# Two tile tables, the last sequences' routing between the first feed-forward tiles, and an earlier low part of the weighted sums

## The diff under test

1. The table of tiles is made in two phases. Phase 0 counts the tokens of the first 24 sequences only (`COUNTED`), uses only whole tiles of each bucket, and fills the first `FULL` = (24*256 - 6*127)//128 = 42 tiles. It is cut into six parts on VectorE, two in each of sequences 28, 29 and 30. Phase 1 makes the other tiles from all the tokens, its six parts one behind each of the feed-forward tiles 16 to 21.
2. The first three loads of token numbers and two of rows are issued in the last sequence, behind quarters 1 and 2 of GpSimd.
3. What was left of the routing of sequences 29 to 31 after the loop is put, in pieces, behind the tiles 0 to 16 on each engine (`routing(c)`); its TensorE results go to a free half of bank 7 (`pTail`). TensorE and ScalarE get waits for it.
4. All 69 tiles are written out; there is no hardware loop, and the small GpSimd operations that stood behind waits in the loop (`alone`) are not issued.
5. In quarters 0 and 1 of a sequence `z_low`, the low part of the weighted sums, stands between the two pairs' masking and no longer behind both.
6. In the loop the input transposes go to `pS[1]` and no longer wait for the second pair's masking; the logits' inputs have two buffers.

```diff
@@ VectorE, a sequence
                     mask_and_min(g, 2 * u)
+                    if u < 2 and not is_first(b):
+                        z_low(q - 2)
                     mask_and_min(g + 1, 2 * u + 1)
-                    if u > 1 or not is_first(b):
+                    if u > 1:
                         z_low(q - 2)
                     sums(g, 2 * u)
...
+                    if u % 2 and COUNTED + 4 <= b < COUNTED + 4 + TABLE_PARTS // 2:
+                        table_part(dve, 0, (b - COUNTED - 4) * 2 + u // 2)
@@ VectorE, after the loop
-            sort_groups(dve, NB - 3)
             z_low(NB * QUADS - 1)
-            group_ranks(dve, NB - 3)
             residual(last_b, pQ[0])
-            stats(dve, NB - 1)
...
-            chunk_table(dve)
             ffn_vector(dve)
@@ VectorE, behind the work of each tile
+            def routing(c):
+                if c == 0:
+                    stats(dve, NB - 1)
+                    sort_groups(dve, NB - 3)
+                elif c == 1:
+                    group_ranks(dve, NB - 3)
+                elif c == 2:
+                    largest(dve, NB - 3)
+                elif c == 3:
+                    pick(dve, NB - 3)
+                    sums_of_picks(dve, NB - 3)
...
+                elif c == 10:
+                    pick(dve, NB - 2)
+                    sums_of_picks(dve, NB - 2)
+                    sigmoids(dve, NB - 1)
...
+                elif 16 <= c < 16 + TABLE_PARTS:
+                    table_part(dve, 1, c - 16)
@@ TensorE, a sequence and a tile
-                            pe.wait_ge(s_masked, g * 2 + 4)
-                            input_transposes(pe, b - 2, par)
+                            input_transposes(pe, b - 2, par, pS[1])
...
+            def routing(c):
+                if c == 0:
+                    input_transposes(pe, NB - 2, 0, pTail)
+                elif c == 3:
+                    places_in(pe, NB - 3, 1, pTail)
+                elif c == 4:
+                    input_transposes(pe, NB - 1, 1, pTail)
+                elif c == 5:
+                    logits(pe, NB - 2, pTail[:, 0:KT * E])
+                    logits(pe, NB - 1, pTail[:, KT * E:2 * KT * E])
+                elif c == 10:
+                    places_in(pe, NB - 2, 0, pTail)
+                elif c == 14:
+                    places_in(pe, NB - 1, 1, pTail)
+                    totals(pe, NB, pTail)
@@ GpSimd
+        def first_gathers(pool, step):
+            if step == 0:
...
+                pool.wait_ge(table_made, 1)
+                for c in range(3):
+                    ids_gather(pool, c, c)
+            else:
...
+                for c in range(2):
+                    gather(pool, c, c, 0)
...
+                    if is_last(b) and u in (1, 2):
+                        first_gathers(pool, u - 1)
@@ all engines
         def each_tile(eng, body):
-            for c in range(3):
-                body(c, c, 0)
-            with eng.Fori(0, (NTL - 3) // RING) as i:
-                for k in range(RING):
-                    body(i * RING + (3 + k), (3 + k) % RING, i if k < 3 else i + 1)
+            for c in range(NTL):
+                body(c, c % RING, c // RING)
```

More of the change, by code:

```diff
@@ L48, in adaln_block_kernel @@
     LIST = NTL + 3
+    COUNTED = 24
+    FULL = (COUNTED * S - BUCKETS * (P - 1)) // P
+    PAD = 4
     RECORD = 2 * D + RW + D
@@ L121, in adaln_block_kernel @@
         mod2_bc = sb("mod2_bc", [P, 2, 3 * D])
[L122 to L123 removed]
+        rT = sb("rT", [P, 2, S])
+        sig = sb("sig", [P, 2, KT, E])
         den = sb("den", [P, KT, E])
@@ L154, in adaln_block_kernel @@
         multiples = sb("multiples", [P, NTILE])
+        totals_sb = sb("totals_sb", [P, BUCKETS])
         tiles_of = sb("tiles_of", [P, BUCKETS])
-        ends = sb("ends", [P, BUCKETS])
+        ends = sb("ends", [P, 2, PAD + BUCKETS])
+        used = sb("used", [P, BUCKETS + 1])
+        capped = sb("capped", [P, BUCKETS + 1])
+        delta = sb("delta", [P, BUCKETS])
+        table_sb = sb("table_sb", [P, BUCKETS * NTILE])
+        bucket = sb("bucket", [P, LIST - min(FULL, LIST - FULL)])
+        work = sb("work", [P, 2, LIST - min(FULL, LIST - FULL)])
         iota_c = sb("iota_c", [P, LIST])
@@ L631, in scatter_ids, with totals @@
                                         ids_u[:, par, k:k + 1], None).then_inc(ids_out[par], 16)
[L633 to L637, removed]
+        TOTALS = slice(KT * BUCKETS, KT * BUCKETS + BUCKETS)
+        def totals(pe, s, dst):
+            pe.matmul(dst[:, TOTALS], ones_h[:], before[:, s % 2, 0], start=True, stop=True).then_inc(total_ps, 1)
@@ L639, in then, with totals_out, table_part @@
+        def totals_out(act, phase, src):
+            act.wait_ge(total_ps, phase + 1)
+            act.activation(totals_sb[:], src[:, TOTALS], ACT.Copy).then_inc(totals_out_done, 1)
+        TABLE_PARTS = 6
+        table_steps = [0]
+        def table_part(dve, phase, part):
             def then(ins):
-                steps[0] += 1
+                table_steps[0] += 1
                 ins.then_inc(table_step, 1)
-                dve.wait_ge(table_step, steps[0])
+                dve.wait_ge(table_step, table_steps[0])
@@ L652, in chunk_table @@
[L652 to L677, removed]
-        def each_tile(eng, body):
-            for c in range(3):
-                body(c, c, 0)
-            with eng.Fori(0, (NTL - 3) // RING) as i:
-                for k in range(RING):
-                    body(i * RING + (3 + k), (3 + k) % RING, i if k < 3 else i + 1)
+            def rowwise(v):
+                return v.rearrange("p (a n) -> p a n", a=1)
@@ new lines, in table_part @@
+            first, n = ((0, FULL), (FULL, LIST - FULL))[phase]
+            cols = slice(first, first + n)
+            whole = [P, n, BUCKETS]
+            tile_no = iota_c[:, 0:n]
+            in_bucket, w0, w1 = bucket[:, 0:n], work[:, 0, 0:n], work[:, 1, 0:n]
+            steps_of = table_sb[:].rearrange("p (b n) -> p b n", n=NTILE)
+            grid = table_sb[:, 0:n * BUCKETS].rearrange("p (n b) -> p n b", b=BUCKETS)
+            now, other = ends[:, 0], ends[:, 1]
+            if part == 0:
+                dve.wait_ge(totals_out_done, phase + 1)
+                then(dve.tensor_tensor(counts[:], totals_sb[:], place0[:], ALU.subtract))
+                then(dve.tensor_tensor(steps_of, rowwise(multiples[:]).broadcast_to([P, BUCKETS, NTILE]),
+                                       row(counts[:]).broadcast_to([P, BUCKETS, NTILE]), ALU.is_lt if phase else ALU.is_le))
+                then(dve.tensor_reduce(tiles_of[:], steps_of, AX_X, ALU.add))
+                if phase:
+                    then(dve.tensor_tensor(tiles_of[:], tiles_of[:], used[:, 0:BUCKETS], ALU.subtract))
+                else:
+                    then(dve.tensor_scalar(tiles_of[:], tiles_of[:], -1.0, None, ALU.add))
+            elif part == 1:
+                then(dve.tensor_copy(now[:, PAD:], tiles_of[:]))
+                for step in (1, 2, 4):
+                    then(dve.tensor_tensor(other[:, PAD:], now[:, PAD:], now[:, PAD - step:PAD - step + BUCKETS], ALU.add))
+                    now, other = other, now
+            elif part == 2:
+                now = ends[:, 1]
+                then(dve.tensor_tensor(grid, row(tile_no).broadcast_to(whole), rowwise(now[:, PAD:]).broadcast_to(whole), ALU.is_ge))
+                then(dve.tensor_reduce(in_bucket, grid, AX_X, ALU.add))
+                if phase:
+                    then(dve.tensor_tensor(delta[:], used[:, 1:BUCKETS + 1], used[:, 0:BUCKETS], ALU.subtract))
+                    then(dve.tensor_tensor(delta[:], delta[:], tiles_of[:], ALU.subtract))
+                else:
+                    then(dve.tensor_scalar(delta[:], tiles_of[:], -1.0, None, ALU.mult))
+                    then(dve.tensor_scalar(capped[:], now[:, PAD - 1:], float(FULL), None, ALU.min))
+            elif part == 3:
+                then(dve.tensor_tensor(grid, grid, rowwise(delta[:]).broadcast_to(whole), ALU.mult))
+                then(dve.tensor_reduce(w0, grid, AX_X, ALU.add))
+                then(dve.tensor_tensor(w0, tile_no, w0, ALU.add))
+                if phase:
+                    then(dve.tensor_tensor(w0, w0, used[:, 0:1].broadcast_to([P, n]), ALU.add))
+                else:
+                    then(dve.tensor_tensor(used[:, 0:BUCKETS], capped[:, 1:BUCKETS + 1], capped[:, 0:BUCKETS], ALU.subtract))
+            elif part == 4:
+                then(dve.tensor_scalar(w0, w0, float(P), None, ALU.mult))
+                then(dve.tensor_scalar(w1, in_bucket, float(REGION), None, ALU.mult))
+                then(dve.tensor_tensor(w0, w0, w1, ALU.add))
+                then(dve.tensor_tensor(w0, w0, iota_p[:].broadcast_to([P, n]), ALU.add))
+                then(dve.tensor_copy(rows_of[:, cols], w0))
+                then(dve.tensor_scalar(w0, in_bucket, 0.5, 1.0, ALU.is_ge, ALU.add))
+            else:
```

(192 more changed lines are left out.)

117 lines of the change are left out of this document (29 added, 88 removed).

## The program it belongs to

```python
h = layernorm(x) * (1 + ca) + sa                  # per sequence
x = x + ga * attention(h)                         # 16 heads of 64, causal, softmax over the queries
h = layernorm(x) * (1 + cb) + sb
scores = sigmoid(h @ gate_weight.T)               # 32 experts in 4 groups of 8
sc = scores + gate_bias
group_scores = top_k(sc in groups, 2).sum(-1)     # the best 2 of the 4 groups are allowed
topidx = top_k(sc where the group is allowed, 6)
tw = scores[topidx] / (sum + 1e-20) * 0.2
routed = sum over the 6 experts of tw * expert(h) # gate, up, silu, down; 64 wide
shared = shared_expert(h)
anchor = anchor_expert[topidx[0] // 2](h)         # 16 anchors, 32 wide
x = x + gb * (routed + shared + 0.1 * anchor)
```

## Where the time went without the edit

| what | value |
|---|---|
| time, median of 3 runs | 1476.49 us (1476.26 to 1477.34) |
| the profiled execution | 1480.29 us, its span 1478.6 us |
| TensorE busy | 1380.3 us, 93% of the span |
| VectorE busy | 1097.6 us, 74% |
| ScalarE busy | 970.0 us, 66% |
| GpSimd busy | 944.3 us, 64% |
| mean granted TensorE clock | 0.976 of full speed |

### One profiled run, no edit

The page is one execution under the profiler, slowest core; times in us unless marked ns, Lnnn a source line. Parts: engine busy times, 40 slices in busy tenths (PEclk is TensorE's granted clock), DMA queues, the critical chain, the costliest instruction groups (busy, mean ns, idle before and its releaser), DMA issues.

```text
span 1478.6 us, 39006 instructions
## 1 busy us (share of the span) xinstructions
PE 1380.3 (93%) x11021; PEld 1182.6 (80%) x11022; DVE 1097.6 (74%) x4893; ACT 970.0 (66%) x3360; POOL 944.3 (64%) x2059
## 2 busy tenths in 40 slices
PE   6999999999999999999999982499999999999998
PEld 4787877777878787777787771499999999999998
DVE  4778888888888888888888874466666666666665
ACT  3998888889888888898888880133333333333333
POOL 2757677677776776777767757355555555555554
PEclk9999999999999999999999995699999999999999
DMA  7510110111101111111010101111111111111110
GB/s 184 141 28 21 38 28 24 42 23 38 28 23 43 22 24 42 23 38 28 23 43 23 31 24 26 26 40 30 37 32 37 37 39 39 27 37 39 37 37 9
DMA packets 76364, 55.86 MB, mean 38 GB/s; under 512 B 32735, under 2 KB 69954, under 8 KB 76224
## 3 DMA queue, kind: packets, MB, share of 16 engines
q1 hardware_dynamic: 65120, 35.75, 9.4%
q0 software_dynamic: 11104, 18.44, 4.7%
HBM read 37.00 MB, written 19.03 MB: 38 GB/s over the span
## 4 chain that ended last, share of the span: by engine, by line
PE 47%; POOL 31%; DVE 8%; issue 7%; ACT 5%; DMA 1%; POOLq 0%; another core or an unknown queue 0%; SPq 0%; DVEq 0%
PE bank L789 11%; PE bank L425 8%; PE bank L426 7%; PE bank L427 7%; POOL vn L1192 6%; PE bank L777 6%; DVE s_sb L1676 5%; POOL token_ids L630 4%; PE bank L1402 4%; ACT s_sb L1557 3%; PE bank L1387 3%; POOL rstd L449 1%; POOL hmod L1177 1%; POOL hmul L465 1%; POOL rstd L1169 1%
## 5 line engine op out<-in xcount | busy, mean ns | idle before, releaser
L1557 ACT ACTIVATE s_sb<-s_sb,smin 128x256 f32<-128x256 f32 (+1 forms) x1024 | 454.2, 454 | 96.6 <-DVE smin L1676 96.4
L1676 DVE CUSTOM_DVE_ANT_0 s_sb<-bank,causal 128x256 f32<-128x256 f32 (+1 forms) x1024 | 293.6, 353 | 16.9 <-PE bank L1387 15.4
L1192 POOL TENSOR_TENSOR vn<-v_sb,rz 128x256 f32<-128x256 f32 x256 | 159.1, 622 | 170.7 <-DVE rz L1667 169.9
L854 ACT ACTIVATE act_sb<-bank 128x512 f32<-128x512 f32 x138 | 82.6, 599 | 217.4 <-PE bank L427 217.4
L1387 PE MATMUL bank<-qk_sb 64*128 64x256 f32 (+1 forms) x2048 | 202.1, 337 | 2.2 <-DVE v_sb L1658 2.2
L1557 ACT ACTIVATION_READ_ACCUMULATOR s_sb<-s_sb,smin 128x1 f32 x1024 | 202.9, 198 | 0.0
L1402 PE MATMUL bank<-s_sb,vn 128*64 128x256 f32 (+1 forms) x2048 | 196.2, 334 | 0.8 <-POOL vn L1192 0.8
L1387 PEld LDWEIGHTS bank<-qk_sb 64*128 64x128 f32 x2048 | 166.2, 187 | 36.3 <-issue 21.9
L425 PE MATMUL bank<-wgu_hi,hT_hi 128*128 (+1 forms) x483 | 182.3, 377 | 2.6 <-DVE hT_lo L890 2.6
L789 PE MATMUL bank<-wd,hidT 128*128 (+1 forms) x1518 | 180.8, 275 | 0.0
L789 PEld LDWEIGHTS bank<-wd,hidT 128*128 128x128 f32 x1518 | 174.9, 192 | 0.0
(11 more groups left out here) (231 smaller groups left out, 3381.4 us busy)
## 6 DMA issues: line engine op xcount, KB each, us to landing
mod_bc<-mod_table SPq DMA_DIRECT2D x32, 192.0 KB, 3.1
mod_bc<-mod_rows SPq DMA_DIRECT2D x32, 128.0 KB, 3.2
token_rows<-hrow SPq DMA_DIRECT2D x32, 128.0 KB, 2.6
token_rows<-x_all SPq DMA_DIRECT2D x32, 128.0 KB, 2.5
token_rows<-mod_bc SPq DMA_DIRECT2D x32, 128.0 KB, 2.7
stage<-in_L_attn_W_qkv_dram SPq DMA_DIRECT2D x1, 1536.0 KB, 8.2
token_rows<-cw SPq DMA_DIRECT2D x32, 48.0 KB, 1.7
ids_sb<-token_ids,place_sb POOLq DMA_INDIRECT x72, 2.7
```

What stands on the lines that cost most here:

```text
L1192: pool.tensor_tensor(vn[:, j % 4].rearrange("p k (h d) -> p k h d", d=DH), v_sb[:, :, j * P:(j + 1) * P].rearrange("p k (h d) -> p k h d", ...
L1557: ins = act.activation(s_sb[:, n, cols], s_sb[:, n, cols], ACT.Exp, bias=smin[:, n, k:k + 1], scale=-1.0, accum_out=zsum[:, j % 4, k, h:h ...
L1676: ins = dve.tensor_tensor_reduce(s_sb[:, n, cols], pS[j % 2 * 2 + h][:, cols], causal[:, cols], 1.0, 3e38, ALU.add, ALU.min, smin[:, n, k: ...
```

## Timing with the edit

Run time went down by 0.84%.

The changed kernel takes 1464.78 us (median of 4 runs, 1462.80 to 1466.31) against 1476.91 us before in the same comparison: ratio 0.9916, 95% interval 0.9903 to 0.9928. It is 12.1 us faster, where 1438.5 us, 38 us faster, had been forecast. The two profiled spans are 1478.6 and 1462.8 us, 15.8 us apart, and the rest of this text divides up those. The profiled execution of the kernel before lies 3.4 us above its median (1480.29 against 1476.91), so some of the 15.8 us is the spread between executions and not the change.

The account below looks back on a forecast made before the run. The prediction took TensorE's path, with its wait between attention and the first tile, to set the time. Terms of -44.5 + 2.5 + 2 + 3 + 2 - 3 = -38 us gave 1438.5 us, range 1428 to 1448 us.

Parts of the forecast that it names:

- The gap: Between attention's end and the first tile's gate product, TensorE's 46.7 us wait shrinks to some 2 us: about 44.5 us gained.
- the cost of the pieces between the tiles: In the feed-forward tiles, 2.5 us of TensorE's own work plus 2 us for VectorE pieces that don't fit its free time.
- TensorE's own share: From 1000 us on TensorE is almost always busy, so its transposes, logits and places add their own length, some 2.5 us.
- The strongest way to end slower: Pieces waiting for other engines' in-order streams hold up some 20 tiles by over 2.3 us each, near 1484 us; slower: 0.03.
- The first loads: In the last sequence of attention, issuing the five first loads on GpSimd costs about 2 us.
- Phase 0 of the table: In sequences 28 to 30, up to 8 us of VectorE work, of which perhaps 3 us reach TensorE.
- The earlier low part: In attention, TensorE's 0.75 us gain in quarter 0 is waited off in quarter 2; 3 us gained for all sequences.

## Looking back

### Why the prediction was right on the direction and wrong on the size

**The gap was right.** The forecast took about 44.5 us off the path between attention and the first tile, because the table and the first loads would be ready and the routing would run elsewhere. The distance there, from attention's last transposes to the first tile's input, fell from 46.0 to 1.3 us, a gain of 44.7 us. This is the main cause of the kernel being faster: with the routing alone put back ahead of the tiles it took 1481.8 us, slower than before the change (ratio 1.0040), and that gap was 33.0 us. By that run 31.7 of the 44.7 us come from moving the routing between the tiles, and the other 13.0 us from having the table and the first loads ready early.

**The step that failed is the cost of the pieces between the tiles.** It was put at 2.5 us of TensorE's own work and 2 us for VectorE. The tiles 3 to 24 lost 22.4 us, five times that; of the 22.2 us between the 38 us that were forecast and the 15.8 us of the two profiled spans this step is 17.9. TensorE's own share was sized well, its pieces' rows add up to 2.9 us; the failure is in the waits for VectorE. The reasoning was that VectorE, busy 320 of 473 us, has 2.4 us free in each tile of 7.6 us, so pieces of 1 to 2.2 us fit. Two things were wrong in it:

- Not all of VectorE's idle time was free. At the start of each tile it reads the numbers of the tile's two groups into registers, two loads of 0.31 us and two register operations of 0.19 us, which are not counted as busy. Before, that fell into a time when VectorE waited for TensorE. Behind a piece it comes on top: 0.3 to 1.4 us ahead of the next result in 15 tiles, 16.6 us in all, and TensorE waits for some of these results, directly and through ScalarE's pieces. With only these loads moved to the middle of the tile the kernel took 1454.1 us (ratio 0.9853 against 0.9916), and 12.1 of the 22.4 us came back.
- A piece costs its wait as well as its length. VectorE's ranks behind tile 12 waited 5.48 us for scores that GpSimd made behind a 4.3 us scatter; TensorE idled 5.09 us and then ran at 0.51 of its clock, so that tile took 15.1 us. With the two GpSimd pieces exchanged the wait was 1.16 us, that tile took 8.6 us and the kernel 1459.3 us (ratio 0.9889). Part of that gain was lost again two tiles on, where ScalarE's piece waits for another late result. The Trainium skill, "PSUM — Partial Sum Buffer", section "Engine vs sequencer instructions", says that the queues of VectorE, ScalarE and GpSimd are strictly first in, first out; the 5.48 us that an unrelated result stood behind one wait agree.

The two causes don't simply add up, since they meet in the same tiles, and the two repairs weren't run together. With both counted (12.1 and 2.8 us) about 7.5 us of the 22.4 remain, for the pieces' own length, TensorE's and ScalarE's pieces and the waits that are left. How they divide was not isolated.

The strongest way to end slower had been named as just this, pieces that wait for other engines' streams. It was priced at 46 us for some 20 tiles; it took 22.4 us, in a few large stalls and many of about 1 us.

**The first loads were mis-sized: 2 us forecast, 5.0 us measured.** Their issue on GpSimd, between two pieces of the last sequence, made TensorE wait 3.06 us for the bucket counts, and it then ran about 4 us at a granted clock of 0.50 to 0.65. With them issued later the last sequence took 20.12 us, not 24.85 (19.85 before the change). The first tile then came 2.2 us later behind it, and the kernel took 1460.6 us (ratio 0.9897 against 0.9916).

**Phase 0 of the table was nearly right:** 3 us forecast, 4.2 us longer in the stretch in which its parts run on VectorE. There TensorE waits 6.2 us, shortly behind the table's parts, for VectorE's masked scores, and did not before; no run left only these parts out.

**The earlier low part was right in its mechanism, wrong as a 3 us gain of the steady sequences.** The forecast said that what TensorE saves in quarter 0 it waits off at GpSimd's results. That is so: sequences stay 26.8 us apart with and without it, and the 0.75 us wait for the low part became a 0.77 us wait for GpSimd's modulated rows. Of its 3 us nothing came in the steady sequences. It may be worth something where the table's parts crowd VectorE: with it put back behind both maskings the kernel took 1470.0 us, about 4 us more by the ratios, most of it there, though the two intervals overlap.

**Still open:** the span's last stretch is 3.1 us longer in the changed kernel, for which the forecast had no term. The trace shows where: GpSimd's closing `DRAIN` takes 6.0 us and not 2.9, and 10.0 us with the routing put back ahead of the tiles. Why it does isn't known. It is not the written-out tiles, with which the kernel before took the same time (ratio 1.0001) and the `DRAIN` 2.9 us. Also open is why a tile behind tile 24 takes 7.573 us and not 7.61.

### What to carry to other kernels

- Idle time of an engine is not room for more work until it is known what fills it: register loads are not counted as busy and hide in waits (the queue's rows of their source line show them). Put them where the engine waits for another one anyway, never behind a piece of filler.
- Filler in an in-order stream costs the wait of its slowest input as well as its length, and the tile's own result stands behind it. Check for each piece that its input is made a full tile earlier, and order the pieces on the producing engine by who waits.
- A wait that is taken away from an engine inside a closed ring of engines comes back under another name; count the ring first.

### What the runs showed of the hardware

- Two register loads on VectorE from a table in SBUF, with their register operations, held its stream for about 1.0 to 1.4 us when nothing hid them (0.31 and 0.19 us each in its queue), and the waits show them as "issue".
- An idle stretch of 5 us on TensorE was followed by 5 us at a granted clock of 0.51, so that a 5.09 us stall made its tile 7.5 us longer. A wait of 1.91 us was followed by 4 us at 0.62, one of 2.13 us by none below 1.00.
- Writing out a hardware loop of 66 tiles on all engines changed the time by 0.01% (interval -0.09% to 0.11%), though TensorE alone has 3,688 matmuls from the fourth tile to the end.
- GpSimd's closing `DRAIN` took 2.9 us in the two kernels whose routing is finished by the old code after attention, 6.0 us in the five with pieces between the tiles, and 10.0 us in the one with the pieces ahead of them.
